# A sandwich of attention and soft mixture on one core: first quads loaded during projection, shift rows on ScalarE's queue, lag four between column scores and value products

## The diff under test

A class `Heads` holds the query, key and value tiles of the quads and is made ahead of projection, so these tiles live in both stages. In projection, from unit 3 on, ScalarE's queue issues two transfers per unit for quads 0 and 1, after a wait for the stores of units 0 and 1; GpSimd fills the constant rows of the four key tiles in units 2 to 5. In `attend` SyncE loads quad 2 at the start. Row units run ahead without regard to the quad's end: 68 before the first column scores, then up to 56 a quad until they are two quads ahead. Their order begins with query tile 6, and the turn of the maxima stands at unit 4. ScalarE's queue issues the shift transfers, at a place computed from the pacing. The value products follow four blocks behind the column scores, with six buffers.

```diff
-def project_qkv(nc, x, w_packed, b_packed, ident, parts_out, v_out):
+class Heads:
+    TWO_ONES = 1 + 0x3F80 / 2 ** 23
+    def __init__(self, place, parts, v):
+        B, _, KT, VCOLS = v.shape
+        self.parts, self.v, self.S, self.VW = parts, v, KT * P, VCOLS // NQUAD
+        self.q_rows = [place.sb(f"q{g}", [P, QUAD, self.S], BF16) for g in range(NQUAD)]
+        self.k_rows = [place.sb(f"k{g}", [P, QUAD, self.S], BF16) for g in range(NQUAD)]
+        self.v_ones = [place.sb(f"v{g}", [P, KT, self.VW]) for g in range(NQUAD)]
+        self.loaded, self.v_loaded = place.sems("loaded", NQUAD), place.sems("v_loaded", NQUAD)
+        self.ones_ready = place.sem("ones_ready")
+    TRANSFERS = len(Q_PART) + len(K_PART) + 1
+    def load(self, eng, g, b, transfers=range(TRANSFERS)):
+        tokens = slice(b * self.S, (b + 1) * self.S)
+        for n in transfers:
+            if n < len(Q_PART) + len(K_PART):
+                of_q = n < len(Q_PART)
+                rows, i = (self.q_rows[g], n) if of_q else (self.k_rows[g], n - len(Q_PART))
+                base = (0 if of_q else HEADS * HD) + g * QUAD * HD
+                src = self.parts[(Q_PART if of_q else K_PART)[i], base:base + QUAD * HD, tokens]
+                eng.dma_start(rows[i * HD:(i + 1) * HD, :, :], src.rearrange("(h r) n -> r h n", r=HD)).then_inc(self.loaded[g], 16)
+            else:
+                eng.dma_start(self.v_ones[g][:, :, :], self.v[b, :, :, g * self.VW:(g + 1) * self.VW]).then_inc(self.v_loaded[g], 16)
+    def ones(self, pool, g):
+        pool.memset(self.k_rows[g][SCORE_ROWS:P, :, :].rearrange("p h n -> p (h n)").bitcast(F32), self.TWO_ONES).then_inc(self.ones_ready, 1)
+def project_qkv(nc, x, w_packed, b_packed, ident, parts_out, v_out, heads):
     B, S, E = x.shape
     HALVES, NT, ET = S // HALF, HALF // P, E // P
...
                         pool.wait_ge(part1_ready, ONE + QKT * u + c + 1)
                         pool.tensor_tensor(parts[k][c][:, 2, :], rest[c][:, :], parts[k][c][:, 1, :], ALU.subtract).then_inc(part2_ready, 1)
+                    if 2 <= u < 2 + NQUAD:
+                        pool.wait_ge(part2_ready, ONE + QKT * u + QKT)
+                        heads.ones(pool, u - 2)
+                        pool.wait_ge(heads.ones_ready, ONE + u - 1)
...
                     if is_unit(u + 1, UNITS):
                         turned_away(u + 1, (j + 1) % 2)
+                    if u == EARLY:
+                        for i in range(2):
+                            act.wait_ge(parts_stored[i], ONE + 16 * QKT)
+                            act.wait_ge(v_stored[i], ONE + 16)
+                    for n in range(2 * (u - EARLY), 2 * (u - EARLY) + 2):
+                        if 0 <= n < 2 * heads.TRANSFERS:
+                            heads.load(act, n // heads.TRANSFERS, 0, [n % heads.TRANSFERS])
+                EARLY = 3
+                assert 2 * (UNITS - EARLY) >= 2 * heads.TRANSFERS
                 rounds(act, body, UNITS, NBUF)
...
+    q_rows, k_rows, v_ones, loaded, v_loaded = heads.q_rows, heads.k_rows, heads.v_ones, heads.loaded, heads.v_loaded
...
-        q_rows = [sb(f"q{g}", [P, QUAD, S], BF16) for g in range(NQUAD)]
-        k_rows = [sb(f"k{g}", [P, QUAD, S], BF16) for g in range(NQUAD)]
-        v_ones = [sb(f"v{g}", [P, KT, VW]) for g in range(NQUAD)]
...
         gate = sb("gate", [1, 2])
-        NPROB = 4
+        NPROB = 6
...
-        for qt in reversed(range(QT)):
+        for qt in (QT - 2, QT - 1, *reversed(range(QT - 2))):
             n = (qt + 1) * P
...
         NU = len(units)
         RING = NU // NROW
-        TURN_AT = 12
+        TURN_AT = 4
...
-        PV_LAG = 3
+        PV_LAG = 4
...
+        START, CATCH_UP = 20, 56
...
                     marks.append(at)
                 at += QUAD * block_columns(kv)[2]
             columns = [width + 32 for _, _, _, width in units]
-            out = [sum(1 for n in range(NU) if sum(columns[:n]) + columns[n] / 2 <= sum(columns) * m / at) for m in marks]
-            out[-1] = NU
+            ends = list(accumulate(columns * B * NQUAD))
+            middle = lambda n: ends[n] - columns[n % NU] / 2
+            done, out = NU + START, []
+            for q in range(B * NQUAD):
+                until = min(done + CATCH_UP, NU * (q + 3), NU * B * NQUAD)
+                first, last = ends[done - 1], ends[until - 1]
+                out.append([done + sum(1 for n in range(done, until) if middle(n) - first <= (last - first) * m / at) for m in marks])
+                out[-1][-1] = until
+                done = until
+            assert done == NU * B * NQUAD
             return out
...
+        PACE = paced_rows()
+        TURNED_BY = [1 + next((n for n in range(NB) if PACE[q][n * QUAD + QUAD - 1] > NU * (q + 2) + TURN_AT), 0) for q in range(B * NQUAD)]
...
-                def load_shift(q, g):
-                    sp.wait_ge(row_used[0], ONE + turn_use(q) + 1)
-                    sp.dma_start(q_rows[g][SCORE_ROWS:SCORE_ROWS + SHIFT_ROWS, :, :],
-                                 shift_T[:, :]).then_inc(shift_loaded[g], 16)
+                def load(q, g, b):
+                    sp.wait_ge(probs_used[NPROB - 1], ONE + BLKS * (q - 3))
+                    heads.load(sp, g, b)
...
-                for g in range(3):
-                    load(g, g, 0, used=False)
-                load_shift(0, 0)
+                heads.load(sp, 2, 0)
...
-                    if not (b == B - 1 and g == NQUAD - 1):
-                        load_shift(q + 1, (g + 1) % NQUAD)
...
-                for g in range(1, NQUAD):
-                    act.activation(ones_rows(g), ones_rows(0), ACT.Copy).then_inc(ones_copied, 1)
+                def load_shift(q, g):
+                    act.wait_ge(row_used[0], ONE + turn_use(q) + 1)
+                    act.dma_start(q_rows[g][SCORE_ROWS:SCORE_ROWS + SHIFT_ROWS, :, :],
+                                 shift_T[:, :]).then_inc(shift_loaded[g], 16)
+                load_shift(0, 0)
                 for k in range(PV_LAG):
                     exponentials(0, k)
                 def body(b, g, two, three):
                     q = b * NQUAD + g
-                    for (ahead, k), kv in ORDER:
+                    for n, ((ahead, k), kv) in enumerate(ORDER):
+                        if n == TURNED_BY[q] and q < B * NQUAD - 1:
+                            load_shift(q + 1, (g + 1) % NQUAD)
                         if not ahead or two or g == NQUAD - 2:
...
-                dve.memset(ones_rows(0), TWO_ONES).then_inc(ones_ready, 1)
-                dve.wait_ge(ones_ready, ONE + 3)
+                dve.wait_ge(mask_ready, ONE + 2)
...
-                def rows_until(q, g, done, until):
+                def rows_until(done, until):
                     for n in range(done, until):
-                        row_unit(q, g, n)
+                        q, u = n // NU, n % NU
+                        if u == 0:
+                            pe.wait_ge(loaded[q % NQUAD], ONE + 16 * 12 * (q // NQUAD + 1))
+                        row_unit(q, q % NQUAD, u)
...
                     q = b * NQUAD + g
-                    g2, b2 = (g + 2) % NQUAD, b + (g + 2) // NQUAD
-                    if two:
-                        pe.wait_ge(loaded[g2], ONE + 16 * 12 * (b2 + 1))
-                    done = 0
+                    done = PACE[q - 1][-1] if q else NU + START
                     for n, ((ahead, k), kv) in enumerate(ORDER):
                         if not two and g == NQUAD - 2 and n == 0:
                             pe.wait_ge(row_used[0], ONE + turn_use(q + 1))
...
-                            if two:
-                                rows_until(q + 2, g2, done, PACE[n * QUAD + h])
-                                done = PACE[n * QUAD + h]
+                            rows_until(done, PACE[q][n * QUAD + h])
+                            done = PACE[q][n * QUAD + h]
                         pv(q, g, b, kv)
-                    assert not two or done == NU
-                PACE = paced_rows()
-                pe.wait_ge(ones_ready, ONE + 3)
-                for g in range(2):
-                    pe.wait_ge(loaded[g], ONE + 16 * 12)
-                    rows_until(g, g, 0, NU)
+                rows_until(0, NU + START)
                 pe.wait_ge(shift_loaded[0], ONE + 16)
-                pe.wait_ge(ones_copied, ONE + NQUAD - 1)
                 for k in range(PV_LAG):
                     for h in range(QUAD):
...
```

More of the change, by code:

```diff
@@ L11 @@
 from math import prod
+from itertools import accumulate
 import concourse.bass as bass
@@ L393, in _, with attend @@
                 rounds(pe, body, UNITS, NBUF)
-def attend(nc, parts_in, v_in, identb, mask, out_T, inverse_out):
-    B, _, KT, _ = v_in.shape
+def attend(nc, heads, identb, mask, out_T, inverse_out):
+    B, _, KT, _ = heads.v.shape
     S = KT * P
     HPAD = 2 * HD
-    VW = QUAD * HPAD
+    q_rows, k_rows, v_ones, loaded, v_loaded = heads.q_rows, heads.k_rows, heads.v_ones, heads.loaded, heads.v_loaded
```

(29 more changed lines are left out.)

## The program it belongs to

```python
# x: (8, 1024, 256) f32; 16 heads of 16 columns; mixture of 64 experts x 32 slots
def _L0_attn_ref(Q, W_packed, b_packed, W_out, b_out):
    qkv = Q @ W_packed + b_packed
    q, k, v = jnp.split(qkv, 3, axis=-1)
    scores = jnp.einsum('bhqd,bhkd->bhqk', heads(q), heads(k)) / math.sqrt(16)
    scores = jnp.where(causal, scores, -jnp.inf)
    probs = jax.nn.softmax(scores, axis=-1)
    attn = jnp.einsum('bhqk,bhkd->bhqd', probs, heads(v))
    return attn.transpose(0, 2, 1, 3).reshape(batch, seq, d) @ W_out + b_out
...
x = x + _layernorm(_L0_attn_ref(_layernorm(x), W_packed, b_packed, W_out, b_out))
x = x + _layernorm(_L0_ffn_ref(_layernorm(x), phi, W, b))
```

## The kernel as it stood

| quantity | before |
|---|---|
| median of 3 runs | 2907.22 us (2903.94 to 2912.99) |
| the profiled execution | 2906.19 us, its span 2904.5 us |
| mean granted clock of TensorE | 0.967 |
| busy share of the span | PE 93%, PEld 67%, DVE 79%, ACT 50%, POOL 26% |
| 0 to 200 us: busy PE / DVE / ACT / POOL | 182.43 / 182.02 / 101.34 / 105.22 us, clock 1.00 |
| 200 to 280 us: the same | 50.90 / 52.22 / 12.80 / 1.54 us, clock 0.51 |
| 280 to 1185 us: the same | 872.42 / 763.72 / 682.05 / 196.56 us, clock 1.00 |
| 1185 us to the end: the same | 1608.37 / 1288.42 / 665.85 / 446.47 us, clock 0.97 |

### One profiled run, no edit

How to read it: one execution, slowest core, us unless ns; L and a number is a source line. 1 busy time by engine, 2 the same in 40 slices (tenths; PEclk the granted TensorE clock), 3 DMA queues, 4 the chain that set the end, 5 groups by cost and what they waited for, 6 DMA issues and landing times.

```text
span 2904.5 us, 51247 instructions
## 1 busy us (share of the span) xinstructions
PE 2714.1 (93%) x19008; PEld 1946.3 (67%) x19008; DVE 2286.4 (79%) x4927; ACT 1462.0 (50%) x2532; POOL 749.8 (26%) x850
## 2 busy tenths in 40 slices
PE   7978999999999999476999999999999998999998
PEld 4642333333333332244899999999999997999997
DVE  8977888889889895276888888888888884666664
ACT  4541777777777777354222222232222224666664
POOL 4540222222121222264322232223222230111111
PEclk9985999999999999787999999999999999999999
DMA  6877454646455551474444445444344446666653
GB/s 209 272 243 101 75 102 85 111 82 106 87 100 94 94 99 30 138 245 135 90 102 102 102 106 131 105 106 106 96 101 107 123 116 231 205 228 206 226 207 109
DMA packets 349745, 385.94 MB, mean 133 GB/s; under 512 B 18868, under 2 KB 299832, under 8 KB 339000
## 3 DMA queue, kind: packets, MB, share of 16 engines
q1 hardware_dynamic: 349496, 382.67, 51.0%
HBM read 221.91 MB, written 159.91 MB: 131 GB/s over the span
## 4 chain that ended last, share of the span: by engine, by line
PE 50%; DVE 1%; issue 1%; POOL 0%; DMA 0%; ACT 0%; SPq 0%; DVEq 0%; POOLq 0%
PE disp_ring L1280 16%; PE disp_slots_ps L1293 15%; PE disp_slots_ps L1636 8%; PE disp_slots_ps L1638 4%; PE disp_ring L1307 4%; PE disp_slots_ps L1623 2%; PE disp_ring L1623 2%; DMA comb_y_raw<-y 0%; DVE disp_probs L1202 0%; DVE disp_batch_max L1196 0%; DVE disp_total L1213 0%; DVE disp_step_max L1204 0%; POOL comb_h L1522 0%; DVE disp_y_sb L1145 0%; DVE comb_y_both L1536 0%
## 5 line engine op out<-in xcount | busy, mean ns | idle before, releaser
L609 ACT ACTIVATE att_probs<-att_col_ps 128x512 f32<-128x512 f32 (+3 forms) x1536 | 662.1, 495 | 264.3 <-PE att_col_ps L739 246.1
L1280 PE MATMUL disp_ring<-moe_phi,moe_xfT 128*128 128x128 f32 x4096 | 483.6, 277 | 12.0 <-ACT disp_kept L1248 7.2
L1268 POOL TENSOR_TENSOR disp_probs<-disp_probs,disp_inverse 128x1024 f32<-128x1024 f32 x128 | 301.6, 2356 | 739.7 <-DVE disp_inverse L1218 739.7
L1253 ACT ACTIVATE disp_probs<-disp_probs 128x1024 f32<-128x1024 f32 x128 | 135.3, 1057 | 700.7 <-DVE disp_probs L1202 700.7
L1280 PEld LDWEIGHTS disp_ring<-moe_phi,moe_xfT 128*128 128x128 f32 x4096 | 472.7, 194 | 13.0 <-ACT disp_kept L1248 7.7
L1293 PE MATMUL disp_slots_ps<-disp_probs,moe_xf 128*128 128x128 f32 x4096 | 478.3, 275 | 2.7 <-POOL disp_probs L1268 2.7
L1293 PEld LDWEIGHTS disp_slots_ps<-disp_probs,moe_xf 128*128 128x128 f32 x4096 | 469.9, 192 | 4.7 <-POOL disp_probs L1268 3.1
L718 PE MATMUL att_row_ps<-att_k,att_q 96*128 96x512 bf16 (+3 forms) x1536 | 428.2, 339 | 42.1 <-DMA att_k<-parts 25.4
L739 PE MATMUL att_col_ps<-att_q,att_k 99*128 99x512 bf16 (+3 forms) x1536 | 438.5, 332 | 18.3 <-ACT att_probs L609 17.7
L739 PEld LDWEIGHTS att_col_ps<-att_q,att_k 99*128 99x128 bf16 x1536 | 147.2, 97 | 382.4 <-issue 179.7
L1636 PE MATMUL disp_slots_ps<-comb_y_both,comb_hi 128*128 128x512 f32 x1024 | 375.3, 407 | 8.8 <-DVE comb_lo L1561 4.6
(11 more groups left out here) (120 smaller groups left out, 3381.5 us busy)
## 6 DMA issues: line engine op xcount, KB each, us to landing
logits<-disp_kept SPq DMA_DIRECT2D x128, 512.0 KB, 5.3
comb_rows<-logits SPq DMA_DIRECT2D x64, 1024.0 KB, 5.5
parts<-qkv_parts SPq DMA_DIRECT2D x64, 384.0 KB, 2.8
att_q<-parts SPq DMA_DIRECT2D x192, 128.0 KB, 5.0
att_k<-parts SPq DMA_DIRECT2D x192, 128.0 KB, 7.4
v_ones<-qkv_v_ones SPq DMA_DIRECT2D x16, 1024.0 KB, 5.7
att_v<-v_ones SPq DMA_DIRECT2D x32, 512.0 KB, 9.7
att_T<-att_o_sb SPq DMA_DIRECT2D x32, 512.0 KB, 3.1
```

The costliest lines, as they stand in the source:

```text
L609: ins = act.activation(probs[i][:, h, 0:width], col_ps[slot][:, 0:width], ACT.Exp, scale=float(HD) ** -0.5)
L1268: pool.tensor_tensor(probs[t % NPROB][:, :, :], probs[t % NPROB][:, :, :], inverse[t % 2][:, :].unsqueeze(1).to_broadcast([P, B, P]), ALU. ...
L1280: ins = pe.matmul(ring[slot][:, b, :], xfT[:, e, b * S + t * P:b * S + (t + 1) * P], phi_sb[:, e, bass.ds(c * P, P)], start=(e == 0), stop ...
```

## Timing with the edit

New time over old: 0.9958, so close to no change.

| | before | changed |
|---|---|---|
| median | 2910.49 us (6 runs) | 2896.61 us (6 runs, 2894.0 to 2901.86) |
| ratio | | 0.9958, 95% interval 0.9946 to 0.9970 |
| the profiled execution's span | 2904.5 us | 2895.3 us |
| first row product | 223.18 us | 212.45 us |
| first column scores | 271.84 us | 248.41 us |

The account below looks back on a forecast made before the run. Projection was taken as TensorE-bound, attention's start as waiting for loads, then its row products as VectorE-paced. Terms -25 (earlier scores), +5, +1, +4 and -3 summed to -18: 2889 us, between 2876 and 2902.

Parts of the forecast that it names:

- The rows start at 209.5 instead of 223.18, and projection pays 4 us: Start of attention: operands loaded during projection gain 13.7 us; early loads, GpSimd fills and ScalarE's issues cost projection 4 us.
- Start and price together: Join of projection and attention: minus 13.7 us for the earlier first rows, plus 4 us for projection's added work.
- Twenty-eight units fewer ahead of the scores are worth 11.5 us: Before the first scores: 68 row units ahead instead of 96; the 28 left out take about 11.5 us.
- These units come back at 5 us, by VectorE's pace, and the longer prologue at 1: First four quads: 56 units for 48, paced by VectorE, plus 5 us; a fourth score block before value products, plus 1.
- 6.5 us of net gain: Start against first four quads: 28 units spared gain about 11.5 us and give back 5 us at VectorE's pace.
- The deeper lag gains 0.1 us in each of 30 quads: Steady quads: lag four pairs narrow scores with other products, gaining 0.1 us in each of 30 quads, 3 us.
- The strongest way to the other side: Quads at lag four: wide scores beside narrow value products, ScalarE delays TensorE 1 us each; +15, about 2922 us; slower: 0.04.

## Afterwards

### Why the prediction was right on the whole and missed one term

The time lies in the range that was given, and the direction is right. The main cause of the gain is the early loads: the first row product starts 10.7 us sooner, and attention ends 11.9 us sooner. With quads 0 and 1 loaded at the start of attention again, and all else as changed, the kernel took 2911.94 us, ratio 1.0016 to the kernel before against 0.9958 with them, and attention ended 15.4 us later. The rest of the change nearly cancels out. No run has the early loads alone.

- *The rows start at 209.5 instead of 223.18, and projection pays 4 us.* They start at 212.45. Of the 25.39 us for which TensorE stood idle there, and which were put down to the loads, 13.94 remain without them: they are the end of projection. The last value store is issued 0.7 us later than before, but so it is, by 1.2, in the kernel with late loads, so that is no price of the loads; another 2.7 lie behind it, where the last stores share the DMA engines with the last early load, and with late loads they were gone. Start and price together were put at 9.7 us of gain and measured 10.7.
- *Twenty-eight units fewer ahead of the scores are worth 11.5 us.* 12.7: the stretch of row products went from 48.66 to 35.96 us.
- *These units come back at 5 us, by VectorE's pace, and the longer prologue at 1.* This is the step that failed. The first four quads gave back 12.8 us (5.2 in the first, 7.6 in the next three). With all 96 units ahead again the first quad took 1.2 us more than before the change, the prologue's share, and the next ones 28.5; so the units came back at 11.6 us, not 5. Attention ended 1.1 us later in that kernel: by the trace a near zero sum where 6.5 us of net gain were counted (its timed ratio, 0.9976 against 0.9958, would allow 5). What was left out first is TensorE's own time: it was busy 52.51 of 54 us before, so it had hardly room for more products. Its busy time (modelled, from the windows) grew by 2.4 us in the first quad, from 37.31 to 39.69, and by 4.3 us in the next three, 6.7 of the 11.6. The other 5 are idle time of TensorE. Of these, 1.2 are a wait in the first quad: with the rows 20 units into a quad the turn was copied only at 275.97, and the shift rows had not landed when TensorE came to them; with all 96 units ahead there was no such wait.

```profile
275.97 0.21 DVE L700 COPY att_shift_T<-att_row_ps 96x128 bf16<-96x128 bf16 x1
...
276.21 0.77 ACTq L657 DMA_DIRECT2D heads_q<-att_shift_T  x1
...
279.21 0.39 PE L781 MATMUL att_col_ps<-heads_q,heads_k 99*128 99x512 bf16 x1 [1.20 <-DMA heads_q<-att_shift_T]
```

- VectorE's pace, on which the 5 us were reckoned (55.9 us of VectorE's work in 54 us is 4 us in four quads), is only part: halving its reductions took the 7.6 us to 5.0. And the number of units isn't the whole: at most 52 a quad instead of 56 made attention end 5.6 us later, and 48 a quad at an offset of 20 units took 33.7 to 35.0 us where a steady quad takes 28.5. TensorE takes its work in program order, and while the rows stand partway through a quad, the turn and the shift rows' transfer meet other blocks of scores. With 48 units at that offset this was seen: 3.8 us more of pauses and 1.6 us more of products, at half clock, in the quad that was read. In the second to fourth quad of the changed kernel TensorE has no wait for shift rows, and with the reductions halved 2.0 us of idle time beyond steady quads still stand there; what causes them stays open.
- *The deeper lag gains 0.1 us in each of 30 quads.* Steady quads are 28.49 us after and 28.50 before. With lag three and four buffers in the changed kernel they are 28.62 us: lag and buffers do bring 0.13 us, and the other parts of the change took as much away. With all 96 units ahead, and with late loads, steady quads are 28.5 as well, so neither of these two took it; the new order of the units and the turn at unit 4 were not taken back in any run.
- *The strongest way to the other side, ScalarE holding TensorE up by 1 us a quad,* did not come: steady quads kept their length, and TensorE waited for ScalarE's exponentials 7.7 us in sum between 262 and 1120 us, where before the change it was 11.2 between 285 and 1130.

The shift rows' move to ScalarE's queue, which the sum left out, is needed beside the early turn: with it undone alone the kernel took 2908.55 us, ratio 0.9998, no faster than before the change. The maxima are now turned while SyncE still issues the next quad's 13 loads. Behind these the small transfer was issued 3.4 us after its rows were ready and landed 9.6 us later (medians in steady quads; the trace is that of the slowest of ten executions); issued by ScalarE it went out within 0.1 us and landed 8.2 us later. Before the change, with the turn at unit 12, SyncE had the loads issued by then, and the transfer landed after 7.6 us. So most of what ScalarE's queue gives is the earlier issue. That the early turn is what makes it necessary is argued from these times; no run took both back together. The Trainium skill, "DMA: Bandwidth & Descriptors", section "Queues, rings and completion order", says that each DMA engine takes turns between the queues that it has work for. The traces bear that out only weakly: among loads the transfer needed 8.2 us in a queue of its own, and 3.0 us where no loads ran.

### What to carry to other kernels

Work taken out of a start-up phase returns in the full phase at the price of that phase. Add it up for every engine that is nearly full there, not only for the one that set the pace of the start-up: here TensorE's own products made up more than half of the price. Then ask what stands in program order beside the moved work, as a shift of one stream against another can cost with the same amount of work. Loads under the stage before were the gain here, at 2.7 us for the last one beside that stage's last stores; whether an earlier last load would save these was not tried. A small transfer on which the critical engine will wait should be issued by an engine that is not issuing bulk loads at that moment; and it should be ready early, for among loads it took some 8 us or more instead of 3, in either queue.

### What the runs showed of the hardware

A short pause can cost TensorE more than its length. After 1.20 us of waiting at 279.21 (changed kernel) a 512-column product took 0.39 us and the granted clock stayed at 1.00. After 1.85 us (shift transfers on SyncE) the same product took 0.56 us. The windows of that kernel before, in and after the pause:

```profile
629.00:631.60 2.60, 2.60 (x30) 1.22 (x27) 2.60 (x11) 2.20 (x8) 1.49 (x4) 1.00 1.17 177
631.60:633.50 1.90, 0.05 (x5) 0.01 (x1) 0.65 (x2) 0.66 (x2) 0.77 (x2) 1.00 0.13 32
633.50:635.50 2.00, 2.00 (x5) 0.71 (x6) 0.69 (x1) 1.16 (x3) 0.00 (x0) 0.52 0.00 0
635.50:637.50 2.00, 2.00 (x11) 0.35 (x9) 0.96 (x3) 1.12 (x3) 0.00 (x0) 0.63 0.00 0
637.50:639.50 2.00, 1.87 (x14) 0.73 (x10) 1.44 (x9) 0.98 (x2) 0.00 (x0) 1.00 0.00 0
```

The clock falls from 2.4 to 1.2 GHz (1.00 to 0.50) and is back about 3.5 us later. The quad with this pause took 31.42 us, 2.9 more than a steady one. The same kernel's pauses of 1.92, 1.83 and 1.48 us were also followed by half clock, in quads of 31.24, 31.40 and 31.05 us; the one of 1.43 us at 546.78 was not. The length of one pause is not the whole: with at most 52 units a quad the clock fell around a pause of 1.20 us that came right after one of 1.61. With 48 units a quad at an offset of 20, pauses of 3.1 to 4.1 us came with half clock in each of the quads with the offset; one of them, with a pause of 3.21 us, was 5.4 us longer than a steady one, 3.8 of it idle time.

A small transfer took longer among bulk loads whichever engine issued it. The 24 KB of shift rows landed 3.0 us after their issue with no loads running, and in steady quads 8.2 us after it from ScalarE's queue, 7.6 from SyncE's queue before the change, and 9.6 from SyncE's queue right behind the loads (medians of 25).
